# A tuned four-layer kernel: three reorderings and one later placement inside the second attention

**Trace summary.** One profiled execution on the slowest core, in us unless ns is written; L12 is line 12 of the kernel. 1 busy time (PEld: TensorE's weight loads), 2 busy tenths in 40 slices (PEclk: granted clock), 3 DMA queues, 4 the chain that ended last, 5 costly groups with the idle time before them and its releaser, 6 DMA issues. The chain is left out here.

```text
span 585.4 us, 14115 instructions
## 1 busy us (share of the span) xinstructions
PE 483.1 (83%) x4416; PEld 386.9 (66%) x4416; DVE 357.5 (61%) x1189; ACT 296.1 (51%) x832; POOL 293.0 (50%) x381
## 2 busy tenths in 40 slices
PE   5779999999987299999538889999899848998980
PEld 3655666666554199989527667677676538998980
DVE  3675678784774435353587789895885763533333
ACT  2214555644554076566546577755654415665650
POOL 3534445555467724565732444533563874455550
PEclk9988999975987599999858899996998967999995
DMA  7999000000000231222199700300000013122216
GB/s 226 312 324 371 33 1 2 1 2 23 16 16 29 65 76 48 74 80 62 53 360 335 270 2 17 131 2 2 15 26 11 29 39 86 46 76 74 76 40 219
DMA packets 28375, 53.71 MB, mean 92 GB/s; under 512 B 4816, under 2 KB 24208, under 8 KB 27248
## 3 DMA queue, kind: packets, MB, share of 16 engines
q1 hardware_dynamic: 23216, 42.17, 22.7%
q0 software_dynamic: 4544, 9.45, 4.8%
q10 hardware_dynamic: 544, 1.20, 0.7%
HBM read 42.32 MB, written 29.81 MB: 123 GB/s over the span
## 5 line engine op out<-in xcount | busy, mean ns | idle before, releaser
L1652 ACT ACTIVATE probs<-ps,w1s 128x128 f32<-128x128 f32 x312 | 89.2, 373 | 51.6 <-PE ps L2078 34.8
L798 POOL DMA_INDIRECT ybuf<-yt,xg x78 | 78.0, 1000 | 68.7 <-DVE yt L1183 58.0
L2078 PE MATMUL ps<-xgT,w1s 128*128 128x128 f32 x624 | 86.4, 283 | 7.2 <-DVE w1s L1117 3.7
L2078 PEld LDWEIGHTS ps<-xgT,w1s 128*128 128x128 f32 x624 | 78.7, 198 | 10.1 <-ACT xgT L1643 6.9
L2086 PE MATMUL ps<-w,probs 128*128 x624 | 82.2, 276 | 0.0
L918 DVE TENSOR_REDUCE negm<-ps 128x2 f32<-128x512 f32 (+1 forms) x96 | 60.4, 685 | 32.8 <-PE ps L1911 26.0
L743 POOL DMA_INDIRECT xbuf<-rsc,sloti x64 | 63.2, 988 | 28.6 <-issue 13.0
L2086 PEld LDWEIGHTS ps<-w,probs 128*128 128x128 f32 x624 | 75.6, 192 | 0.0
L1566 ACT ACTIVATE probs<-ps 128x512 f32<-128x512 f32 x96 | 51.5, 604 | 37.5 <-PE ps L1934 36.9
L688 POOL TENSOR_SCALAR_AFFINE_SELECT probs<-probs 128x512 f32<-128x512 f32 x64 | 39.1, 636 | 50.1 <-ACT probs L1566 49.4
L1117 DVE COPY w1s<-w 128x516 f32 x78 | 33.9, 435 | 44.2 <-issue 34.3
(11 more groups left out here) (273 smaller groups left out, 1056.5 us busy)
## 6 DMA issues: line engine op xcount, KB each, us to landing
xbuf<-in_c_pads SPq DMA_DIRECT2D x16, 1122.0 KB, 18.8
xg<-xbuf SPq DMA_DIRECT2D x78, 66.0 KB
w<-in_w SPq DMA_DIRECT2D x2, 2064.0 KB, 23.5
w<-in_w SPq DMA_DIRECT2D x2, 2048.0 KB, 35.7
w<-ybuf SPq DMA_DIRECT2D x5, 512.0 KB, 5.4
ybuf<-yt,xg POOLq DMA_INDIRECT x78
probs<-in_c_sel ACTq DMA_DIRECT2D x2, 512.0 KB, 5.3
bias<-in_b SPq DMA_DIRECT2D x2, 512.0 KB, 31.2
```

Source lines behind the costliest of these rows:

```text
L798: pool.indirect_dma_start(out=ybuf[l][:, :], out_offset=bass.IndirectOffsetOnAxis(ap=xg[n % AHEAD][:, D:D + 1].bitcast(I32), axis=0), in_= ...
L1652: ins = act.activation(hidT[n % 3][:, c * P:(c + 1) * P], ps[:, q, c * P:(c + 1) * P], ACT.Gelu if l == 0 else ACT.Relu, bias=w[:, FF + c: ...
L2078: mm = pe.matmul(ps[:, n % 2, c * P:(c + 1) * P], w[:, c * P:(c + 1) * P], xgT[n % 2][:], start=True, stop=True)
```

**Starting point.**

| what | value |
|---|---|
| measured time, median of 3 | 584.76 us (583.26 to 592.48) |
| profiled execution's own time | 587.3 us |
| its span | 585.4 us |
| mean granted TensorE clock | 0.886 |
| busy: TensorE | 483.1 us, 83% |
| busy: VectorE | 357.5 us, 61% |
| busy: ScalarE | 296.1 us, 51% |
| busy: GpSimd | 293.0 us, 50% |

**Computes.**

```python
def _L1_attn_ref(x, norm_w, Wq, Wk, Wv, Wo, Wu):      # 16 heads of 8, SEG = 32
    xn = x * rsqrt(mean(x * x) + EPS) * norm_w
    q, k, v = (proj(Wq), proj(Wk), proj(Wv))
    pq = jax.nn.elu(q) + 1.0
    pk = jax.nn.elu(k) + 1.0
    S_chunk = jnp.einsum('bnchk,bnchv->bnhkv', pkc, vc)
    S_cum = jnp.cumsum(S_chunk, axis=1)
    S_excl = S_cum - S_chunk
    boundary_states = S_cum
    inter = jnp.einsum('bnchk,bnhkv->bnchv', pqc, S_excl)
    A = jnp.einsum('bnchk,bndhk->bnhcd', pqc, pkc) * tri
    intra = jnp.einsum('bnhcd,bndhv->bnchv', A, vc)
    denom = jnp.einsum('bnchk,bnchk->bnch', pqc, z) + EPS
    attn_out = ((inter + intra) / denom[..., None]).reshape(B, T, D) @ Wo.T
    x_out = x + attn_out
    ...
    attn_w = jax.nn.softmax(jnp.concatenate([sc_cached, sc_cur], axis=-1), axis=-1)
    h_retrieved = jnp.einsum('btn,bthk,bnhkv->bthv', gates_cached, pq, boundary_states)
    return gate_current * x_out + h_retrieved

def _L1_ffn_ref(x, gate_w, gate_b, w1, b1, w2, b2):
    probs = jax.nn.softmax(xt @ gate_w + gate_b, axis=-1)
    _, idx = jax.lax.top_k(probs, TOP_K)
    ...
```

**Change tried.** Four things are moved within the second attention; no instruction is added or taken away. GpSimd masks the scores of a step before it computes the remainder (`mask1` before `rest_of1`). TensorE turns the outputs (`turn_o1`) and makes the second look-up (`look_states(c, 1)`) before the spread (`spread1`) in step 1, and the banks of the ring change order with them. The gate products of groups 0 and 1 move from the end of the step in which their rows are copied to the head of the next, behind its scores, as they already stood for the later groups. VectorE takes the logits of groups 0 and 1 at the end of that step, just before `choose`, instead of at its head.

```diff
--- before.py
+++ after.py
@@ -43,7 +43,7 @@
 TILES = [(2 * g[0], 2 * g[-1] + 2) for g in GROUPS]
 SLOW0 = dict(turn=2, copy=3, gate=3, logits=4, second=5, rank=6, slots=7)
 FAST0 = dict(turn=1, copy=2, gate=2, logits=3, second=3, rank=3, slots=4)
-SLOW1 = dict(turn=2, copy=3, gate=3, logits=4, second=4, rank=5, slots=6)
+SLOW1 = dict(turn=2, copy=3, gate=4, logits=4, second=4, rank=5, slots=6)
 LAST1 = (dict(turn=1, copy=2, gate=2, logits=2, second=2, rank=2, slots=3), dict(turn=1, copy=2, gate=2, logits=2, second=2, rank=3, slots=3))
 AFTER = ((SLOW0, SLOW0, FAST0, FAST0), (SLOW1, SLOW1) + LAST1)
 SENT1 = {19: (0, 0), 20: (1, 0), 21: (2, 0), 22: (3, 0), 26: (4, 1), 27: (5, 1), 28: (6, 1), 29: (7, 1), 31: (8, 2), 32: (9, 10, 11, 2), 35: (12, 13, 3)}
@@ -443,7 +443,7 @@
                     yield ("count", q, 0)
 
         def gates_first(l, q):
-            return l == 1 and q >= COUNTED
+            return l == 1
 
         def size(q):
             return TILES[q][1] - TILES[q][0]
@@ -517,18 +517,18 @@
             for c, s in STEPS1:
                 if inside(c):
                     yield from (("prob", c, 2 * s + n) for n in range(2))
-                if due(1, 4 * c + s, "gate") >= COUNTED:
+                if due(1, 4 * c + s, "gate") >= 0:
                     yield ("gate", due(1, 4 * c + s, "gate"), 0)
                 if s == 0 and inside(c + 1):
                     yield ("pkT", c + 1, 0)
                 if s == 0 and inside(c):
                     yield ("look", c, 0)
-                if s == 1 and inside(c + 1):
-                    yield from (("sel", c + 1, n) for n in range(4))
                 if s == 1 and inside(c - 1):
                     yield ("tok", c - 1, 0)
                 if s == 1 and inside(c):
                     yield ("look", c, 1)
+                if s == 1 and inside(c + 1):
+                    yield from (("sel", c + 1, n) for n in range(4))
                 if s == 1 and inside(c + 2):
                     yield ("xT", c + 2, 0)
                 if s == 2 and inside(c + 1):
@@ -838,10 +838,10 @@
                 roots(("sh", 1))
                 roots(("z", 1))
                 for c, s in STEPS1:
+                    if inside(c):
+                        mask1(4 * c + s)
                     if s == 0 and inside(c + 1):
                         rest_of1(c + 1)
-                    if inside(c):
-                        mask1(4 * c + s)
                     if group(1, 4 * c + s) >= 0:
                         roots((1, group(1, 4 * c + s)))
                     if s == 1 and mixed_from(c) >= DIRECT:
@@ -1470,9 +1470,8 @@
                 for c, s in STEPS1:
                     u = 4 * c + s
                     q = due(1, u, "logits")
-                    if q >= 0:
+                    if q >= COUNTED:
                         take_logits(1, q, ring_banks(1, q))
-                    if q >= COUNTED:
                         choose(1, q)
                     q = due(1, u, "slots")
                     if q >= COUNTED:
@@ -1510,8 +1509,10 @@
                     if s == 3 and inside(c + 2):
                         round_elu(c + 2)
                     combine_rest(c, s)
-                    if 0 <= due(1, u, "second") < COUNTED:
-                        choose(1, due(1, u, "second"))
+                    q = due(1, u, "logits")
+                    if 0 <= q < COUNTED:
+                        take_logits(1, q, ring_banks(1, q))
+                        choose(1, q)
                     if group(1, u) >= COUNTED:
                         norm_rows(1, group(1, u))
                     if 0 <= group(1, u - 1) < COUNTED:
@@ -2283,12 +2284,12 @@
                         turn_keys(c + 1)
                     if s == 0 and inside(c):
                         look_states(c, 0)
-                    if s == 1 and inside(c + 1):
-                        spread1(c + 1)
                     if s == 1 and inside(c - 1):
                         turn_o1(c - 1)
                     if s == 1 and inside(c):
                         look_states(c, 1)
+                    if s == 1 and inside(c + 1):
+                        spread1(c + 1)
                     if s == 1 and inside(c + 2):
                         turn_x1(c + 2)
                     if s == 2 and inside(c + 1):
```

**Predicted.** TensorE, busy 16 to 18 of every 18 us in the second attention, was taken as the bound; 1.7 us won and 2.75 us lost gave about +1 us on 584.8: 585.8 us, range 580 to 591.

**Effect.** Slower: a run takes 1.9% more time than it did.

The changed kernel takes 598.08 us (median of 10 runs, 593.43 to 603.87) against 586.81 us (median of 10, 582.83 to 592.48): ratio 1.0194, interval 1.0149 to 1.0239. It is about 11 us slower, clear of the noise; whether by more than 2% is left open, as the interval holds 1.02. The profiled execution is one of the slower ones, 608.93 us with a span of 606.9 us.

The account below looks back on a forecast made before the run.

Parts of the forecast that it names:

- the round c = 0: Second attention: added waits were priced only for c = 1, 2 and 3; no wait or loss was given for c = 0.
- the masks: GpSimd masks before remainder: about 0.6 us back in c = 5, nothing in c = 1 and 3; c = 2's gain meets the new wait.
- the gate products: At the next step's head both waits for the turned rows, about 0.5 us each, go: 1.1 us won.
- two new waits of 1.8 us: New stalls in c = 2 and 3 that may bring the same clock fall there, against the 5 us clock gain.
- the forecast 1 us: Whole kernel: 1.7 us won and 2.75 us lost, together about +1 us on 584.8 us.
- Which banks are waited for: Step 2's scores wait for VectorE's look-up additions: loss 1.35 us in c = 3, 1.1 in c = 2, 0.3 in c = 1.
- all the slack that was forecast: Rounds after c = 3: said to have slack, so no loss was counted there from waiting for the look-up's bank.
- The hope on the other side: With the gate wait and c = 5's 1.78 us wait gone, the clock holds through 394 to 404 us: 5 us back, 580.5 us.

**Why the prediction was wrong.**

The prediction gave 585.8 us (580 to 591), about 1 us more than before; the kernel took 598.1, some 11 us more. That TensorE would newly wait for VectorE's additions was foreseen, and nearly in its size; what such a wait does to the clock was named and left out of the sum. Three smaller steps missed as well: the round c = 0, the masks and the gate products.

**The main cause.** (c is the round, one sequence each, and s its step, 0 to 3.) The outputs and the second look-up moved ahead of the spread, and their PSUM banks moved with them in the ring of seven. The bank of the look-up is now the one that the scores of step 2 take, so TensorE may not begin them before VectorE has added the look-up to `X`. VectorE also carries the mixing of the experts' results in the rounds c = 0 to 3; in c = 0, 2 and 3 TensorE stands still there for 2.1 to 2.3 us (in c = 1 for 0.98), and behind that its granted clock fell to 1.2 GHz for nearly all of step 2 (five of six cases in the traces of two executions, of 608.93 and 600.81 us, called first and second trace here), at about 4.5 us each: 11.71 us against 7.25 us for the same step behind the same wait of 2.29 us. Three runs show it. With only TensorE's order and its ring put back the kernel took 588.9 us. With nothing but a wait for these additions put ahead of step 2's scores in the kernel before, that one took 596.5 us for 586.4. And with the order left and four useless products laid into that wait in c = 0, 2 and 3 the clock stayed at 1.0 in all three steps and the kernel took 591.5 us for 598.1. So roughly 7 of the 11 us are the clock behind these waits. The other 4 to 5 us are the waits and what the rest of the change did not win; no run takes them apart.

**The step that failed: the sum counted the new waits and not the clock behind them.** The prediction said that two new waits of 1.8 us might bring a fall, set this against a gain of 5 us from the two waits that were to go, and put neither into the sum. But the trace of before already showed it: waits of 2.12 us in c = 0 and of 1.78 us in c = 5 were each followed by a half clock. The lengths were at hand too: the half clock had cost the stretch 394 to 404 us about 5 us. As an estimate, two falls at 4.5 us on top of the forecast 1 us give 10 us, and 11 were measured. That this comes so close is partly luck: the two traces had three falls and two, one of them each time in c = 0, which the forecast did not have, the 6.6 us that the filling gave back are one and a half, and the 1.1 us that the gate products were to win did not come.

The Trainium skill's page "TensorE: Matmul & The Clock Gate", in the section "What's actually happening", has the array run at 1.2 or at 2.4 GHz by how busy it has been, with nothing between. The traces agree: the clock read in stretches of 1 us inside these steps is 0.50 or 1.00, but for the stretches in which it changes. Its section "A second HAM failure mode: psum-queue depth-cycling" tells of a kernel that cycles through PSUM banks and whose clock goes up and down because TensorE idles briefly and often between groups of products. Here single waits for a bank of a ring, of 0.95 to 2.3 us, were followed by falls.

**Which banks are waited for.** That step 2's scores would wait for the additions was right, and the size nearly so where it was priced. With the clock taken out (from the trace in which it stayed up, or from the kernel with the four useless products) steps 1 and 2 together grew by 1.3 us in c = 2 (1.1 forecast), by 1.6 us in c = 3 (1.35 forecast) and by 0.4 us in c = 1 (0.3 forecast). The round c = 0 was overlooked: it has a wait of 2.14 us too, and a fall. There the kernel before ran step 1 at a granted clock of 0.79, behind a wait of 2.12 us for the masks; TensorE came late to the scores for that reason, and VectorE's end did not show. Nor did the later rounds have all the slack that was forecast: c = 5 waits 0.62 us for the same additions.

**Masks ahead of the remainder.** The forecast let this run into the new wait in c = 2 and gain 0.6 us in c = 5. The gain was there: step 1 of c = 5 went from 8.18 to 6.97 us, its wait from 1.78 to 1.15 us, and its clock held. That masks ahead are without harm elsewhere was wrong. With the masks put back behind the remainder the changed kernel took 592.6 us instead of 598, its waits in c = 0 and 2 went from 2.14 and 2.29 us to none and 1.30 us, and the clock of their steps 2 held. In c = 2 a wait of 0.62 us at the products with the masked scores and one of 1.30 us at the next scores had become one of 2.29 us; in c = 0 a wait of 2.12 us in step 1, with the clock at half for between 3 and 4 us behind it, had become one of 2.14 us before step 2, with about 10 us at half. With TensorE's order alone changed the ratio was 1.0069, with masks and gate products alone 1.0046 and not clear of 1, with all of it 1.0194 and 1.0173. The parts seem to make each other worse: by the times that is not clear of the noise, by the lengths of the waits it is so.

**Gate products at the next step's head.** Forecast: both waits go, 1.1 us won. The two waits, 0.49 and 0.45 us, did go. In their place the scores of the next step wait 0.95 us each time for `means`, ScalarE's last copy of a step, in c = 4 and c = 6 and in every kernel of the study with this part in it. The scores needed that bank before as well; but TensorE was at the gate products until the copy had ended, and came late. First before, then the second trace of the changed kernel:

```profile
393.39 1.05 PE L1859 MATMUL ps<-gates,rowsT 128*128 128x8 f32 x8 [0.49 <-issue]
393.47 0.23 ACT L1734 ACTIVATE means<-ps 128x8 f32<-128x8 f32 x1
394.37 1.11 PE L2138 MATMUL ps<-qst,kst 32*128 32x128 f32 x8
...
407.73 0.23 ACT L1735 ACTIVATE means<-ps 128x8 f32<-128x8 f32 x1
408.10 0.66 PE L2139 MATMUL ps<-qst,kst 32*128 32x128 f32 x8 [0.95 <-ACT means L1735]
408.69 1.06 PE L1860 MATMUL ps<-gates,rowsT 128*128 128x8 f32 x8
```

Step 3 of c = 3 and of c = 5 went from 3.35 and 3.31 to 2.83 and 2.82 us, but the gate products, 1 us, left that step for the next: 0.5 us of waiting and 1 us of products went out of it, 0.95 us of waiting came in. At equal clock the part costs about 0.5 us each time, an estimate, and wins nothing. The prediction did not ask what the gate products had been covering.

**The hope on the other side** was a clock that holds through 394 to 404 us once the gate waits are gone. Those waits went, but the waits for `means` took their place, and the clock fell there too. (5 us off the forecast 585.8 is 580.8, not the 580.5 given.) It was 0.75 and 0.67 in steps 0 and 1 of c = 4 in the second trace, after 0.50 and 0.64 before.

**What to carry to other kernels.**

Where results go through a ring of banks, a move of one producer changes the waits of others that are a whole ring away: list for each producer whose reader it will wait for, and when that reader is done, for every entry whose place shifts or that is now reached earlier. Before taking away a short wait of TensorE, ask where it will stand next; if another engine sets the pace there, two short waits become one long one, as 0.62 and 1.30 us became 2.29 us here. And price a wait by what the traces show behind such waits: here a fall of the clock cost twice as much as the wait itself, and 1.9 us of useless products in each of three gaps were worth 6.6 us together.

**What the runs showed of the hardware that was not expected.**

- Waits of TensorE of 1.3 to 2.3 us between dense stretches can halve its clock for some 10 us. Ahead of step 2's scores, waits of 2.14 to 2.29 us were followed by a fall in five of six cases, those of 1.83 and 1.85 us in c = 3 both times, and those of 1.30 and 1.31 us in c = 2 not at all. In the kernel before with nothing added but a wait for VectorE's additions at that place, the clock fell behind 1.35 us in c = 2 and 1.32 us in c = 7, and not behind the six others of 1.05 to 1.36 us. It is not a matter of the wait's length alone: the same 2.29 us in c = 2 of the same kernel was followed by a fall in one execution and not in the other.
- Falls came behind shorter waits too. In all five kernels with the gate products behind the scores, in six traces, the 0.95 us wait for `means` was followed by a mean clock of 0.57 to 0.78 in the step behind it, both times in each trace: 12 of 12. Where the gate products stood ahead of the scores, behind waits of 0.44 to 0.49 us, the clock fell both times in the kernel before (0.50 and 0.62 in the next step) and with TensorE's order alone changed (0.62 and 0.65), and neither time with the added wait for VectorE (1.00). No run here separates the wait from the products that stand beside it.
- The fall comes late, and not always by as much. In the first trace the wait of c = 0 ended at 336.02, and the clock read in stretches of 1 us was 0.86 in the first and 0.50 from 337 to 346. In the second trace the wait for `means` ended at 408.10, and the clock was 1.00 until 410, 0.82 in the next 1 us and 0.50 from 411 to 417.
- How long it stays down differs. Behind the wait of 1.78 us in c = 5 of the kernel before it was at half for between 3 and 4 us (the stretch 421.2 to 425.2 has 0.57), behind the gate products for about 10 us (394.37 to 404.5 has 0.50). No run here settles what decides that.

```profile
394.37:404.50 10.13, 10.13 (x76) 7.53 (x76) 5.51 (x27) 5.61 (x13) 3.69 (x5) 0.50 0.01 2
421.20:425.20 4.00, 3.94 (x31) 3.44 (x25) 1.82 (x6) 2.38 (x5) 3.48 (x5) 0.57 0.05 17
```
